# The preparation of a state scan moved into the first attention's projections, and two of its states into the mixing layer

**Profiler page.** The page is one execution under the profiler, slowest core; times in us unless marked ns, Lnnn a source line. Parts: engine busy times, 40 slices in busy tenths (PEclk is TensorE's granted clock), DMA queues, the critical chain, the costliest instruction groups (busy, mean ns, idle before and its releaser), DMA issues.

```text
span 552.2 us, 6895 instructions; the slowest of 8 cores (542.8 to 552.2 us)
## 1 busy us (share of the span) xinstructions
PE 460.4 (83%) x2072; PEld 308.6 (56%) x2072; DVE 409.6 (74%) x430; ACT 246.1 (45%) x424; POOL 182.9 (33%) x137
## 2 busy tenths in 40 slices
PE   2899989998988993789999998991379973799995
PEld 2578877776666441334443333440257752699994
DVE  2567459995882799499999999999995948455644
ACT  3535356674373511345867674422313442244430
POOL 0064435774471112350233132743326635000001
PEclk9989877887878887579999998996579977699998
DMA  8700053442245054700000000000007203244501
GB/s 221 245 1 2 0 136 86 123 116 58 58 116 153 0 110 118 212 37 1 0 1 0 0 2 1 0 1 0 0 2 209 96 0 113 88 144 154 189 2 38
DMA packets 11667, 39.10 MB, mean 71 GB/s; under 512 B 2016, under 2 KB 2400, under 8 KB 10352
## 3 DMA queue, kind: packets, MB, share of 16 engines
q1 hardware_dynamic: 11632, 38.67, 24.1%
HBM read 38.14 MB, written 0.52 MB: 70 GB/s over the span
## 4 chain that ended last, share of the span: by engine, by line
PE 37%; DVE 31%; issue 20%; ACT 6%; POOL 4%; DVEq 1%; DMA 1%; POOLq 0%; SPq 0%; ACTq 0%
PE psum L109 8%; PE psum L110 7%; PE psum L111 7%; DVE s_state L1142 6%; DVE s_state L1151 4%; PE psum L364 3%; PE psum L438 3%; DVE s_state L1159 2%; PE psum L418 2%; ACT r_p L556 2%; DVE moments L129 2%; PE psum L406 2%; DVE s_exp L1119 2%; POOL var_eps L138 1%; PE psum L958 1%
## 5 line engine op out<-in xcount | busy, mean ns | idle before, releaser
L899 PE MATMUL psum<-f_xT,f_w 128*128 128x512 f32 x176 | 79.3, 606 | 2.1 <-ACT f_xT L1030 2.1
L1214 POOL TENSOR_TENSOR s_y<-s_y,s_state 128x1024 f32<-128x1024 f32 x16 | 37.9, 2372 | 109.5 <-DVE s_state L1159 109.5
L1151 DVE TENSOR_TENSOR_SCAN s_state<-s_decay,s_state 128x2048 f32<-128x2048 f32 x16 | 72.5, 4531 | 1.2
L138 POOL TENSOR_TENSOR var_eps<-mean_var,ln_eps 128x1 f32<-128x1 f32 x20 | 13.0, 648 | 143.5 <-DVE mean_var L131 143.5
L741 POOL TENSOR_TENSOR r_p<-r_p,r_inv_sum 128x768 f32<-128x768 f32 (+3 forms) x32 | 50.0, 1576 | 28.6 <-DVE r_inv_sum L680 28.5
L899 PEld LDWEIGHTS psum<-f_xT,f_w 128*128 128x128 f32 x176 | 33.3, 193 | 43.4 <-issue 43.4
L1043 ACT ACTIVATE s_decay<-s_dt,s_a 128x511 f32<-128x511 f32 x64 | 40.9, 709 | 13.7 <-DVE s_state L1151 13.6
L556 ACT ACTIVATE r_p<-psum,r_neg_max 128x384 f32<-128x384 f32 (+3 forms) x64 | 33.3, 527 | 30.0 <-DVE r_neg_max L661 17.8
L911 PE MATMUL psum<-f_down,f_hT 128*128 128x512 f32 x88 | 40.8, 619 | 0.0
L109 PE MATMUL psum<-w_xl,w_hi 128*128 128x256 f32 x128 | 37.1, 290 | 2.0 <-DVE w_xl L1637 2.0
L110 PE MATMUL psum<-w_xh,w_lo 128*128 128x256 f32 x128 | 37.0, 289 | 0.0
(11 more groups left out here) (190 smaller groups left out, 1091.3 us busy)
## 6 DMA issues: line engine op xcount, KB each, us to landing
w_raw<-in_w_chunks SPq DMA_DIRECT2D x8, 1536.0 KB, 6.5
f_words<-in_f_words SPq DMA_DIRECT2D x17, 512.0 KB, 5.4
f_scales<-in_f_scales SPq DMA_DIRECT2D x17, 256.0 KB, 5.5
r_raw<-in_wqkv SPq DMA_DIRECT2D x3, 1024.0 KB, 11.9
l_raw<-in_l_w SPq DMA_DIRECT2D x4, 768.0 KB, 10.8
x<-in_x SPq DMA_DIRECT2D x4, 256.0 KB, 5.0
r_raw_o<-in_wout SPq DMA_DIRECT2D x1, 1024.0 KB, 13.4
l_wo_raw<-in_l_wo SPq DMA_DIRECT2D x1, 1024.0 KB, 7.0
```

The lines of the kernel that those rows point to most:

```text
L899: done = nc.tensor.matmul(plan.psum((what, t)), k.f_w[:, col:col + P], k.f_xT[:, c, :], start=c == 0, stop=c == NE - 1)
L1151: nc.vector.tensor_tensor_scan(flat, k.s_decay[:, n % 2].rearrange("p t l -> p (t l)"), flat, 0.0, ALU.mult, ALU.add).then_inc(k.s_state_o ...
```

**Starting point.**

| what | busy us of 552.2 |
|---|---|
| TensorE matmul | 460.4 |
| VectorE | 409.6 |
| ScalarE | 246.1 |
| GpSimd | 182.9 |

**Reference program.**

```python
x = ln(x + causal_attention(x, Wqkv, Wout))                 # 16 heads, rotary
x = ln(x + x @ softmax(energy(ctx @ Wq, ctx @ Wk)).T)       # the "mixing layer"
x = ln(x + rms(down(silu(gate(x)) * up(x))))                # 4-bit weights, unpacked on the chip
x = ln(x + linear_attention(x))
x = ln(x + selective_scan(ctx))                             # depends on ctx alone
x = ln(x + feed_forward(x))
# selective_scan(ctx), 512 channels, 512 tokens, 16 states:
u  = silu(conv4(ctx @ in_proj.T) + conv_b)
dt_low, B, C = split(u @ x_proj.T)
dt = softplus(dt_low @ dt_proj.T + b)
for t: state = state * exp(dt * A) + (dt * u) * B[t];  y = sum(state * C[t]) + D * u
```

**Patch.** Input projection, convolution, the projection to B, C and dt, and the dt matmuls are issued between the projections of the first attention. The softplus takes seven steps of the attention, so 7 pieces of weights are unpacked in its steps and the other 10 beside the states 2 to 9; the two additions of the softplus that GpSimd did are one VectorE operation. State 0 is driven and scanned in the last steps of the attention, state 1 in the mixing layer; 22 half tiles of gate and up stand beside states 2 to 9, the down tiles beside states 10 to 13, one state later than each finished tile was before in relation to the last state. The output weights of the attention come and are split later. B and C, and the turned mixing weights, are written to DRAM and read back, since their place is used in between. The two context halves come from one copy of the context, exchanged and scaled by a flag.

```diff
+OUT_HIGH = 6
+POLY = (0.0, -1 / 2, 1.0)
+FIRST_DECAY, DECAY_FREE = 24, UNIT.index((TILES[3], 1))
+FIRST_SPREAD, FIRST_SCAN = UNITS, UNITS + 1
...
-    order = [("mq", 4), ("mk", 5)] + [(("xT0", f), f) for f in range(NE)]
+    order = [(("xT0", f), f) for f in range(NE)] + [("mq", 4), ("mk", 5)] + [(("in", t), 4 + t) for t in range(NE)]
     order += [(("E", i), (6, 7, 4, 5)[i]) for i in range(NE)]
     order += [(("qkv", tt, part), (3 * tt + part) % 4) for tt in range(NT) for part in range(3)]
     order += [(("aT", f), 4 + f) for f in range(NE)]
-    order += [(("turn", tt, part, g), 4 + g) for tt in range(NT) for part in range(2) for g in range(GROUPS)]
+    for tt in range(NT):
+        if tt == 1:
+            order += [("proj", 6)] + [(("dt", t), 4 + t) for t in range(NE)]
+        order += [(("turn", tt, part, g), 4 + g) for part in range(2) for g in range(GROUPS)]
...
-    k.r_wo_hi = k.buffer("r_wo_hi", 64 * KB, [P, NE, E], F32R)
-    k.r_wo_lo = k.buffer("r_wo_lo", 72 * KB, [P, NE, E], F32R)
+    k.r_wo_hi = k.buffer("r_wo_hi", 28 * KB, [P, NE, E], F32R)
+    k.r_wo_lo = k.buffer("r_wo_lo", 36 * KB, [P, NE, E], F32R)
...
-            sp.dma_start(k.m_w[:], d["m_w"]).then_inc(k.m_w_in, 16)
-            sp.dma_start(k.m_bias[:], d["m_bias"]).then_inc(k.m_w_in, 16)
             sp.dma_start(k.m_ctx[:], d["m_ctx"]).then_inc(k.m_ctx_in, 16)
         if part == 1:
-            sp.dma_start(k.rope[:], d["rope"]).then_inc(k.rope_in, 16)
+            sp.dma_start(k.s_w_in[:], d["s_w_in"]).then_inc(k.s_w_in_in, 16)
+    for to, source in ((k.s_w_proj[:], d["s_w_proj"]), (k.s_a_log[:], d["s_a_log"]), (k.s_sel[0:DT_ROW, :], d["s_sel"])):
+        sp.dma_start(to, source).then_inc(k.s_w_ok, 16)
     sp.dma_start(k.mask[:], d["mask"]).then_inc(k.mask_in, 16)
+    sp.dma_start(k.f_shift[:], d["f_shift"]).then_inc(k.f_shift_in, 16)
+    for f in range(NE):
+        k.r_plan.wait_released(sp, ("aT", f))
+    sp.dma_start(d["kept_aT"], k.m_aT0[:]).then_inc(k.m_aT_out, 16)
+    sp.wait_ge(k.m_aT_out, 16)
+    sp.dma_start(k.s_w_dt[DT_ROW:DT_ROW + DT_RANK, :], d["s_w_dt"]).then_inc(k.s_w_dt_in, 16)
+    k.r_plan.wait_released(sp, "proj")
+    sp.dma_start(d["kept_bc"], k.s_bc0[0:DT_ROW, :].bitcast(F32)).then_inc(k.s_bc_out, 16)
...
+def first_scalar_loads(k, act):
+    d = k.d
+    act.dma_start(k.m_w[:], d["m_w"]).then_inc(k.m_w_in, 16)
+    act.dma_start(k.m_bias[:], d["m_bias"]).then_inc(k.m_w_in, 16)
+    act.dma_start(k.rope[:], d["rope"]).then_inc(k.rope_in, 16)
+    act.dma_start(k.flags[:], d["flags"]).then_inc(k.flags_in, 16)
+    act.dma_start(k.s_small[:], d["s_small"]).then_inc(k.s_small_in, 16)
+def late_loads(k, sp):
+    d = k.d
+    k.r_plan.wait_full(sp, ("qkv", NT - 1, 2))
     sp.dma_start(k.r_raw_o[:], d["wout"]).then_inc(k.r_w_in[3], 16)
-    sp.dma_start(k.f_shift[:], d["f_shift"]).then_inc(k.f_shift_in, 16)
-    sp.dma_start(k.flags[:], d["flags"]).then_inc(k.flags_in, 16)
+def kept_loads(k, sp):
+    d = k.d
+    sp.wait_ge(k.s_bc_out, 16)
+    sp.wait_ge(k.s_poly_ok, len(POLY) + 1)
+    sp.dma_start(k.s_bc[0:DT_ROW, :].bitcast(F32), d["kept_bc"]).then_inc(k.s_bc_in, 16)
+    for j in range(2):
+        k.r_plan.wait_full(sp, ("S", UNITS - 1, j))
+    sp.wait_ge(k.m_aT_out, 16)
+    sp.dma_start(k.m_aT[:], d["kept_aT"]).then_inc(k.m_aT_in, 16)
...
+    def scan_inputs():
+        pe.wait_ge(k.s_w_in_in, 16)
+        for t in range(NE):
+            plan.wait_free(pe, ("in", t))
+            for c in range(CT):
+                done = nc.tensor.matmul(plan.psum(("in", t)), k.s_w_in[:, c, t * P:(t + 1) * P], k.m_ctx[:, c, :],
+                                        start=c == 0, stop=c == CT - 1)
+            plan.filled(done, ("in", t))
...
+    def project_states():
+        pe.wait_ge(k.s_w_ok, 3 * 16)
+        plan.wait_free(pe, "proj")
+        for t in range(NE):
+            pe.wait_ge(k.s_u_ok, t + 1)
+            done = nc.tensor.matmul(plan.psum("proj")[0:DT_ROW + DT_RANK, :], k.s_w_proj[:, t, :], k.s_u[:, t, :],
+                                    start=t == 0, stop=t == NE - 1)
+        plan.filled(done, "proj")
+    def steps_of_time():
+        plan.wait_released(pe, "proj")
+        pe.wait_ge(k.s_w_dt_in, 16)
+        rows = slice(DT_ROW, DT_ROW + DT_RANK)
+        for t in range(NE):
+            plan.wait_free(pe, ("dt", t))
+            plan.filled(nc.tensor.matmul(plan.psum(("dt", t)), k.s_w_dt[rows, t * P:(t + 1) * P], k.s_dt_low[rows, :],
+                                         start=True, stop=True), ("dt", t))
...
+            if tt == 0 and part == 1:
+                scan_inputs()
+            if tt == 2 and part == 0:
+                project_states()
+            if tt == 2 and part == 1:
+                steps_of_time()
         if tt == 0:
             energies()
-        elif tt == 1:
-            for f in range(NE):
-                plan.wait_free(pe, ("aT", f))
-                for i in range(NE):
-                    pe.wait_ge(k.m_a_ok, i + 1)
-                    done = nc.tensor.transpose(plan.psum(("aT", f))[:, i * P:(i + 1) * P],
-                                               k.m_a[:, i, f * P:(f + 1) * P], k.ident[:])
-                plan.filled(done, ("aT", f))
+        if tt == 1:
+            turn_mixing()
...
+        if step == FIRST_SPREAD:
+            pe.wait_ge(k.s_bc_in, 16)
+            spread_row(k, pe, 0)
...
-    weight_high(3)
+    act.wait_ge(k.flags_in, 16)
+    act.wait_ge(k.s_small_in, 16)
+    for t in range(NE):
+        plan.wait_full(act, ("in", t))
+        nc.scalar.copy(k.s_xi[:, t, BEFORE:], plan.psum(("in", t))[:, 0:OWN])
+        plan.released(nc.scalar.activation(k.s_xi[:, t, 0:BEFORE], plan.psum(("in", t))[:, OWN:], ACT.Copy,
+                                           scale=k.flags[:, 1:2]), ("in", t))
...
+    def begin_convolution(t):
+        plan.wait_released(act, ("in", t))
+        nc.scalar.activation(k.s_conv[:, t, :], k.s_xi[:, t, :], ACT.Identity, scale=k.s_small[:, t, TAPS - 1:TAPS],
+                             bias=k.s_small[:, t, TAPS:TAPS + 1]).then_inc(k.s_conv_begun, 1)
+    def convolved():
+        act.wait_ge(k.s_w_ok, 3 * 16)
+        nc.scalar.activation(k.s_a[:], k.s_a_log[:], ACT.Exp).then_inc(k.s_a_exp_ok, 1)
+        for t in range(NE):
+            act.wait_ge(k.s_conv_ok, (t + 1) * (TAPS - 1))
+            nc.scalar.activation(k.s_u[:, t, :], k.s_conv[:, t, :], ACT.Silu).then_inc(k.s_u_ok, 1)
+    def projected_states():
+        plan.wait_full(act, "proj")
+        act.wait_ge(k.m_aT_out, 16)
+        rows = slice(DT_ROW, DT_ROW + DT_RANK)
+        nc.scalar.copy(k.s_dt_low[rows, :], plan.psum("proj")[rows, :])
+        nc.scalar.copy(k.s_bc0[0:DT_ROW, :], plan.psum("proj")[0:DT_ROW, :]).then_inc(k.s_hi_ok, 1)
+    def distances():
+        act.wait_ge(k.s_bc_out, 16)
+        plan.wait_full(act, ("dt", NE - 1))
+        for t in range(NE):
+            nc.scalar.activation(k.s_abs[:, t, :], plan.psum(("dt", t)), ACT.Abs,
+                                 bias=k.s_small[:, t, TAPS + 1:TAPS + 2]).then_inc(k.s_abs_ok, 1)
...
+            begin_convolution(0)
+            begin_convolution(1)
+        if tt == 2:
+            projected_states()
+            distances()
         values(tt)
         if tt == 1:
             for f in range(NE):
                 plan.wait_full(act, ("aT", f))
-                plan.released(nc.scalar.copy(k.m_aT[:, f, :], plan.psum(("aT", f))), ("aT", f))
+                plan.released(nc.scalar.copy(k.m_aT0[:, f, :], plan.psum(("aT", f))), ("aT", f))
         if tt >= 1:
             turned_heads(tt - 1)
         stack_high(tt)
         if tt == 0:
             exponentials_of_energies()
+            begin_convolution(2)
+            begin_convolution(3)
+        if tt == 1:
+            convolved()
+        if tt == 2:
+            act.wait_ge(k.s_abs_ok, NE)
+            nc.scalar.activation(k.s_abs[:], k.s_abs[:], ACT.Exp, scale=-1.0).then_inc(k.s_e_ok, 1)
+    act.wait_ge(k.s_max_ok, 1)
+    nc.scalar.activation(k.s_log[:], k.s_log[:], ACT.Ln, bias=1.0).then_inc(k.s_ln_ok, 1)
...
+        if step == OUT_HIGH:
+            weight_high(3)
+        if 0 <= step - FIRST_DECAY < NE:
+            first_decay(k, act, step - FIRST_DECAY)
...
+    def convolve(t):
+        dve.wait_ge(k.s_conv_begun, t + 1)
+        for j in range(TAPS - 1):
+            if j > 0:
+                dve.wait_ge(k.s_conv_ok, t * (TAPS - 1) + j)
+            back = TAPS - 1 - j
+            nc.vector.scalar_tensor_tensor(k.s_conv[:, t, back:], k.s_xi[:, t, 0:S - back], k.s_small[:, t, j:j + 1],
+                                           k.s_conv[:, t, back:], ALU.mult, ALU.add).then_inc(k.s_conv_ok, 1)
...
-    weight_low(1, k.r_wk_lo_ok)
...
+    def rows_low():
+        dve.wait_ge(k.s_hi_ok, 1)
+        low = slice(DT_ROW // 2, DT_ROW)
+        plan.released(nc.vector.tensor_tensor(k.s_bc0[low, :], plan.psum("proj")[low, :], k.s_bc0[low, :].bitcast(F32),
```

(316 more changed lines are left out.)

256 lines of the change are left out of this document (73 added, 183 removed).

**Effect.** Change in run time: +1.3%.

The changed kernel took 564.22 us (median of 4 runs, 558.29 to 570.2), the kernel before 556.97 us (median of 4, 552.4 to 559.12). The ratio is 1.013, with a 95% interval from 1.007 to 1.020: slower, though by less than 2%. The ratio is taken over the fast runs, in which neither die fell behind at a lower clock; the run of 570.2 us isn't one of them. The profiled execution took 563.77 us; its slowest core, core 5, had a span of 562.2 us.

A forecast was written before the change was run, and what follows sets the result against it. VectorE and the order of dependent steps were to bound the stretch losing work, TensorE the projections. About -29 us there and +20 us in the attention gave net -9 us: 546 us, range 531 to 558 us.

The forecast's parts named there:

- The gain: Behind the attention: -41.7 us preparation, -12 mixing layer, -4.5 loop start, +29 unpackings and products beside the states, about -29 us.
- small holes of TensorE: In the projections: short TensorE waits were to take perhaps 6 us of the 18.6 us of added matmuls, leaving 12 us.
- the price in the attention's steps: Attention steps: softplus for nine unpacking stages 4 us, scan, decays and weight split 1 us, waits for B and C 3 us.
- The rival of the clock: Beside the states: TensorE's lower clock makes the loss; posed for the experiments, no chance given.
- The rival of the waits: In the projections: in-order waits of the new chain hold them up; posed for the experiments, no chance given.
- The way to the other side: All 18.6 us of matmuls show, queues cost 12 us, TensorE takes back 16 us; about 573 us; chance of slower 0.13.

**Why the prediction was wrong.**

The forecast was 546 us, 9 us less than before, with a range of 531 to 558 us and a chance of 0.13 for slower by over 1%. The measured time is 564.22 us against 556.97 us, 1.3% more.

- **The gain was right in its sum, not in its terms.** Ending the preparation behind the mixing layer, unpacking no weights in it and taking them in beside the states was priced at about -29 us. From the attention's last sum to the linear attention's input the slowest core took 221.1 us before and 191.7 us after, -29.4 us. That this met the forecast so closely is luck: cores with a clock of 0.94 there gained 35.6 us (221.1 to 185.5), and two terms were off in opposite ways. On the slowest core 20.0 us came up to the mixing layer's last norm (43.4 to 23.4 us), where 12 had been forecast. The forecast took out seven unpackings and put in state 1, but left out that the convolution leaves this stretch as well, 9.59 us of VectorE (the row below). Behind the norm 9.4 us came (177.7 to 168.3 us), where the terms gave 17: at a clock of 0.80 TensorE's half tiles took some of it back beside the states.

```profile
185.52 9.59 DVE L1083 SCALAR_TENSOR_TENSOR s_conv<-s_xi,s_small,s_conv 128x512 f32<-128x512 f32 x12 [1.35 <-ACT s_xi L1007]
```

- **The main cause of the slowdown is the attention, which grew by 34.8 us on the slowest core** (last sum from 180.4 to 215.2 us), where +20 us had been forecast, 12 in the projections and 8 in the steps. Both parts failed. It was shown by cutting the added work short with order and waits left as they were: with softplus, products, GpSimd's additions, matmuls and convolution all short, the attention ended 27.8 us earlier in the mean over the cores, of 37.7 us that it had grown by, and the kernel took 529.24 us, 0.962 of the kernel before.
- **The larger miss: the projections.** Matmuls of 18.6 us were to show as 12 us, with 6 us taken by small holes of TensorE, and VectorE's convolution, 12.8 us, and part of the softplus, put into VectorE's idle time, were given no price. The first score maximum came 21.3 us later on the slowest core, 22.7 us in the mean. The holes weren't there: from 28 us to that mark TensorE had been idle for only 2.1 us of 51.4 us before the change. The matmuls themselves were no dearer than forecast, 15.4 us (7.0, 4.7 and 3.7). Made single-pass, they moved the mark by 6.0 us, or perhaps 9 to 11 us at like clock. All cuts together, the convolution's among them, moved it by 13.7 us. TensorE's wait for the silu behind the convolution was 4.5 us, grew to 5.8 us with single-pass matmuls, and was 2.6 us with the convolution short too; how much of the growth the convolution makes was not tried alone. TensorE also waited 3.5 us for VectorE's low part of the last query tile. The softplus operations ahead of that low part were not the main reason: with them and the later ones short the mark moved by 0.9 us, some 2 us at like clock. So the step that failed is limiting the cost to TensorE's matmuls, less holes that didn't exist. Of the 9 us that stayed with all cuts (mean over the cores), how much is what was left of the shortened work and how much is ScalarE's work, the writes to DRAM and the waits was not told apart.
- **The other miss: the price in the attention's steps.** The prediction charged the trade of nine unpacking stages for softplus steps on VectorE with 4 us, the first scan, the decays and the split of the output weights with 1 us, and the waits for B and C to be written with 3 us. From the first score maximum to the last sum the slowest core went from 101.0 to 114.5 us, the mean from 98.5 to 113.6 us, and back to 99.4 us with the added work short. VectorE's softplus operations and products alone, cut to 16 columns, gave back 10.5 us of the whole attention; GpSimd's D*u and low part of the output weights alone gave back 6.0 us. As busy time the trade was not mispriced: on the slowest core, between the marks, the softplus and the products took 13.2 us and the unpacking fell by 10.6 us. What the price missed is where they stand: the long ones come in the first six steps, between the maxima of the first units, where only five short unpacking stages went, and the other four stages went from the end. At the ninth reciprocal of a row sum, 23.3 us behind the first maximum before and 32.6 us after, 9.3 of the 13.5 us were already lost:

```profile
102.71 0.15 DVE L680 RECIPROCAL r_inv_sum<-r_row_sum 128x2 f32<-128x2 f32 x1
```

```profile
133.31 0.15 DVE L890 RECIPROCAL r_inv_sum<-r_row_sum 128x2 f32<-128x2 f32 x1
```

  The first drive and scan of a state took 6.7 us of VectorE at the end of the steps, and GpSimd's 11.4 us of new operations were not priced at all, though GpSimd scales every unit's probabilities.
- **The rival of the clock.** The changed kernel's times depend on it more than the forecast had. Three half tiles a state make TensorE the limit at a granted clock of 0.81 (13.6 us a period). The cores with a clock of 0.94 needed 6.2 us less for that stretch, and those with 0.91 in the last stretch 7.8 us less there than the slowest core. Between the shortest cores of the two kernels the change costs 2.9 us, between the slowest 10.0 us. So some 7 us of the slowest core's loss go with the clock. The clock can't stand for the missed forecast, though: where 9 us were to be gained, even the shortest cores show a loss of 2.9 us, and the attention is 40.5 us longer between them. Whether the change brings the lower clock with it was not shown.
- **The rival of the waits.** With the projection to B, C and dt one projection later, TensorE's busy time from 56 to 70 us rose by 2.5 us and the first score maximum stayed at 100.5 us (mean, 100.7 before that edit). The clock in the projections was lower in that run (0.89 to 0.92 against 0.93 to 0.95), so a gain of 3 to 5 us may be hidden in it, and this rival stays open for the projections. It can't explain the steps, whose growth went away with all waits in place.
- **The way to the other side that was named beforehand** had 573 us: all matmuls show and queues hold up the attention for another 12 us, 30.6 us together, and TensorE takes back 16 us beside the states. The first two happened about so, 34.8 us. The third was 6.2 us at most.

Added up for the slowest core: 21.3 + 13.5 - 29.4 + 4.6 = +10.0 us, the difference of the spans (562.2 and 552.2 us).

**What to carry to other kernels.**

Work that moves out of a serial stretch has to be priced on the engine that will wait for it, and in the steps where it will stand, not as a total against an engine's idle share: here 29 us were gained and 35 us paid. An engine that is idle for half of a stretch may still release what the busy engine needs next, so look at the longest operations that are put between two such releases. Before moving, list for each engine of the receiving stretch what is added, GpSimd included, and take the durations that its operations have beside a busy VectorE.
